# The first feed-forward layer over two tiles in float32r instead of one tile in three bf16 pieces, with new slots, a closing stage and smaller key stores

### What does this kernel compute?

```python
x = layernorm(x + attention(x))      # 16 query heads of 16, one shared key and value head, softmax over 512
x = layernorm(x + ffn(x))            # gelu(x @ T(W1).T + b1) @ T(W2).T + b2, hidden 1024, T(W) in {-1, 0, 1}
x = layernorm(x + ssm_cfc(x))        # B_all = norm(x) @ B_w.T + B_b, decayed cumsum over 512 positions,
                                     # then a gated recurrence: h = ff1*(1-t) + t*ff2, each from [state, h]
x = layernorm(x + quantised_linear(x))   # FP6 blocks of 32 for both operands
# T(w) = clip(round(w / mean|w|), -1, 1)
# recurrence per position: ff1, ff2 = tanh(cat @ w.T + b); t = sigmoid(0.1 * (cat @ ta.T) + cat @ tb.T + biases)
```

### What does the change do?

The first layer works on two tiles at once. `x1half` holds x1 of a pair as two float32r pieces, and each turn does half of the 1024 hidden columns for both tiles of a pair: 16 matmuls of 256 columns per turn. The second layer of a turn adds that half into the two tiles' 512 output columns; the sum of the first half goes into `x1b`, the second into `x2r`. So the sum comes a turn later, and `LEAD` changes: PAIRED -2, SUM -3, SSM -4, REC -8, OUT -9. GELU covers 256 columns per instruction, and the three DVE operations on the bf16 pieces become one. Every slot table is new; `OWN_AT` gives turns -1 to 7 tables of their own. The single turn after the attention is replaced by a closing stage (`CLOSING_AT`) four turns long, with 32 recurrence steps whose mixing DVE does instead of POOL, and the tail has 32 steps. LAST is no longer in column quarters. Of the keys only the 16 rows that are read later are stored: 16 transfers of 64 KB, not 4 of 512 KB.

```diff
-LEAD = dict(LOAD=4, X=3, Q=2, MAX=1, ATTN=0, FFN=-1, SSM=-2, REC=-6, OUT=-7)
+LEAD = dict(LOAD=4, X=3, Q=2, MAX=1, ATTN=0, FFN=-1, PAIRED=-2, SUM=-3, SSM=-4, REC=-8, OUT=-9)
 
 
 BANK_USES = (
-    dict(OT="FFN", ATT="FFN", PROJ="FFN", X1T="FFN", FFN1A="FFN", F2_0="FFN"),
-    dict(TURND="OUT", LAST="OUT", XT="X", Q="Q", OUT="OUT", TURNX="SSM", B="SSM", NM="MAX", FFN1B="FFN"),
+    dict(OT="FFN", ATT="FFN", PROJ="FFN", X1T="FFN", FFN1A="PAIRED", F2_0="PAIRED"),
+    dict(TURND="OUT", LAST="OUT", XT="X", Q="Q", OUT="OUT", TURNX="SSM", B="SSM", NM="MAX", FFN1B="PAIRED"),
 )
 
 
-PE_AT = dict(INPUT=0, F2_0=275, F2_1=280, F2_2=285, F2_3=285, F2_4=286, F2_5=288, F2_6=299, F2_7=302, TURND=279, LAST=322, XT=50, Q=12, OUT=128, OT=65, ATT=73, PROJ=90, TURNX=149, B=160, X1T=217, NM=204, FFN1A=247, FFN1B=249)
-ACT_AT = dict(OT=44, TURND=339, XT=104, Q=29, Q8=253, TURNX=196, ATT=145, X1T=230, GELUA=238, GELUB=239, X1=194, X2=178, X4=496)
-DVE_AT = dict(Q=23, X4R=362, X2R=52, OT=62, X3R=171, X3=239, QUANT=240, XN=148, LN1=157, BS=190, SCAN=236, ORDER=182, X1P=216, HLOA=240, NM=216)
-POOL_AT = dict(LN4=418, LN3=97, LN2=6, LNI=8, QIN=192, X2S=77, XD=214, X3B=193, LN1=15, X1B=116, STATES=165, HLOB=219)
-SP_AT = dict(MOVE=15, X2F=200, STORE=89, OUTST=406, XLD=59, NMPLACE=95)
+PE_AT = dict(INPUT=-5, F2_0=308, F2_1=319, F2_2=323, F2_3=323, F2_4=323, F2_5=333, F2_6=346, F2_7=349, TURND=317, LAST=375, XT=95, Q=4, OUT=158, OT=118, ATT=126, PROJ=137, TURNX=180, B=193, X1T=223, NM=217, FFN1A=240, FFN1B=242)
+ACT_AT = dict(OT=11, TURND=268, XT=15, Q=0, Q8=247, TURNX=96, ATT=25, X1T=221, GELUA=234, GELUB=242, X1=207, X2=221, X4=504)
+DVE_AT = dict(Q=20, X4R=327, X2R=42, ST2=44, OT=53, X3R=127, X3=235, QUANT=242, XN=81, LN1=82, BS=175, SCAN=209, ORDER=158, X1P=228, HLOA=274, NM=232)
+POOL_AT = dict(LN4=331, LN3=108, LN2=46, LNI=53, QIN=247, X2S=238, XD=253, X3B=161, LN1=95, X1B=198, STATES=121, HLOB=254)
+SP_AT = dict(MOVE=207, X2F=237, STORE=227, OUTST=508, XLD=217, NMPLACE=208)
...
+OWN_AT = {
+    -2: dict(
+    ),
+    -1: dict(
+        PE=dict(NM=71),
+        DVE=dict(NM=141),
+        SP=dict(NMPLACE=213),
+        BEAT=dict(PAIR=(-1, -1, -1, -1, -1, 54, 131, 206), MAX=(-1, -1, -1, -1, -1, -1, 132, 198)),
+    ),
...
+CLOSING_AT = dict(
...
...
+QUARTERED = ("INPUT", "Q", "OUT", "PROJ", "B")
 TAIL = dict(OUT=0, X3R=0, LN3=0, STATS3=1, X3=3, X3B=4, QMAX=4, QSCALE=5, QIN=6, Q8=7, XD=8, TURN=9, COPY=9, LAST0=10, LAST1=11, X4R=11, STATS4=12, LN4=12, X4=14, INPUT=1)
-TAIL_SSM = dict(F2=0, X2R=0, LN2=0, X2=2, X2S=2, XN=4, TURN=4, COPY=4, B=5, BS=5, SCAN=6)
...
-    FIRST, END = -LEAD["Q"], TILES - LEAD["FFN"]
+    FIRST, END = -LEAD["Q"], TILES - LEAD["SSM"]
     REC0, OUT0 = END + LEAD["REC"], END + LEAD["OUT"]
+    REC_CLOSING = TILES + LEAD["REC"]
+    HELD = 4
...
+    tables = dict(PE=PE_AT, ACT=ACT_AT, DVE=DVE_AT, POOL=POOL_AT, SP=SP_AT)
+    kinds = {}
+
+    def closing_tiles(engine, name, kind):
+
+        first = TILES + LEAD[kind] - tables[engine][name] // SLOTS
+        end = REC0 if name == "INPUT" else TILES
+        return range(first, min(first + END - TILES, end))
+
+    def closing(engine, name, kind):
+
+        if (engine, name) not in kinds:
+            ms = closing_tiles(engine, name, kind)
+            at = CLOSING_AT.get(engine, {}).get(name) or [SLOTS * i + tables[engine][name] % SLOTS for i in range(len(ms))]
+            assert len(set(at)) == len(ms) == len(at)
+            kinds[engine, name] = dict(zip(at, ms))
+        return kinds[engine, name]
+
+    def slots_of(n):
+
+        return range(SLOTS * (END - TILES if n == TILES else 1))
+
+    def gates_in(m):
+
+        return gate_bank if m <= REC_CLOSING else max_bank[m % 2]
+
+    def own(n):
+
+        return OWN_AT.get(n, {})
+
+    def place(engine, name, n):
+
+        return own(n).get(engine, {}).get(name, tables[engine][name] % SLOTS)
+
+    def tile_at(engine, name, kind, n, at):
+
+        if n == TILES:
+            return closing(engine, name, kind).get(at)
+        late = tables[engine][name] // SLOTS
         m = n - late + LEAD[kind]
-        return m if at == slot and live(m) and (kind not in ("X", "Q", "LOAD") or n - late >= 0) else None
-
-    def beat_at(name, at):
-
-        return BEAT_AT[name].index(at) if at in BEAT_AT[name] else None
+        return m if at == place(engine, name, n) and live(m) and (kind not in ("X", "Q", "LOAD") or n - late >= 0) else None
+
+    def beat_at(name, n, at):
+
+        if n == TILES:
+            slots = CLOSING_AT.get("BEAT", {}).get(name)
+            if slots is None:
+                slots = [SLOTS * i + slot for i in range(1 if name == "VALUES" else END - TILES) for slot in BEAT_AT["STEP" if name == "MIX" else name]]
+                if name == "MIX":
+                    slots = [slot - 1 for slot in slots[1:] + [SLOTS * (END - TILES)]]
+        else:
+            slots = own(n).get("BEAT", {}).get(name, BEAT_AT[name])
+        return slots.index(at) if at in slots else None
 
...
-        return 3 * min(j, STEPS * REC0) + 2 * max(j - STEPS * REC0, 0)
+        return 3 * min(j, STEPS * REC_CLOSING) + 2 * max(j - STEPS * REC_CLOSING, 0)
...
-        w1Tb = sb("w1Tb", [P, KT, F], BF16)
+        w1T = sb("w1T", [P, KT, F], F32R)
...
-        hseq = sb("hseq", [P, 2, STEPS, B])
+        hseq = sb("hseq", [P, HELD, STEPS, B])
...
-        x1b = sb("x1b", [P, D])
-        x1piece = sb("x1piece", [P, 3, KT, P], BF16)
-        x1rest = sb("x1rest", [P, KT, P])
-        x2r = sb("x2r", [P, D])
+        x1b = sb("x1b", [P, 2, 2, D])
+        x1half = sb("x1half", [P, 2, 2, KT, 2, P], F32R)
+        x2r = sb("x2r", [P, 2, D])
...
-            one_block(NB, range(END - TILES))
+            tile_time(NB, 0, TILES)
...
-                sp.dma_start(k_dram[r].rearrange("t c f -> (t c) f"), khalf[:, :, :].bitcast(F32).rearrange("p a s -> p (a s)")).then_inc(k_written, 16)
+                for t in range(TT):
+                    sp.dma_start(k_dram[r, t, 0:DK, :], khalf[32 * t:32 * t + DK, :, :].bitcast(F32).rearrange("p a s -> p (a s)")).then_inc(k_written, 16)
 
             def place_keys(r):
 
-                sp.wait_ge(k_written, 16 * (r + 1))
+                sp.wait_ge(k_written, 16 * TT * (r + 1))
                 sp.wait_ge(ones_set, 2 * r + 3)
                 settle(sp)
                 for at, g, piece in PLACES:
...
-            def in_quarters(out, weights, moving, start, stop):
-
+            def multiplied(name, out, weights, moving, start, stop):
+
+                if name not in QUARTERED:
+                    return pe.matmul(out(slice(0, P)), weights, moving, start=start, stop=stop, skip_group_check=True)
                 for q in range(0, P, 32):
-                    last = pe.matmul(out(q), weights[:, q:q + 32], moving, start=start, stop=stop, tile_position=(0, q), skip_group_check=True)
+                    last = pe.matmul(out(slice(q, q + 32)), weights[:, q:q + 32], moving, start=start, stop=stop,
+                                     tile_position=(0, q), skip_group_check=True)
                 return last
+
+            def turned_block(name, out, src):
+
+                if name not in QUARTERED:
+                    return pe.transpose(out(slice(0, P)), src, ident[:, :])
+                return multiplied(name, out, src, ident[:, :], True, True)
 
...
-                prev = hseq[:, m % 2, k - 1, :] if k else hseq[:, (m + 1) % 2, STEPS - 1, :]
+                prev = hseq[:, m % HELD, k - 1, :] if k else hseq[:, (m - 1) % HELD, STEPS - 1, :]
...
-            def second_layer(f):
-                pe.matmul(gen_bank[0][:, 0:D], hhi[:, f, :], w2T[:, f, :], start=(f == 0), stop=False, skip_group_check=True)
-                return pe.matmul(gen_bank[0][:, 0:D], hlo[:, f, :], w2T[:, f, :], start=False, stop=(f == FT - 1), skip_group_check=True)
+            def second_layer(j, i):
+
+                f, t = divmod(i, 2)
+                out = gen_bank[0][:, t * D:(t + 1) * D]
+                of_f = w2T[:, FT // 2 * (j % 2) + f, :]
+                pe.matmul(out, hhi[:, i, :], of_f, start=(i == 0), stop=False, skip_group_check=True)
+                return pe.matmul(out, hlo[:, i, :], of_f, start=False, stop=(f == FT // 2 - 1), skip_group_check=True)
+
+            def first_layer(j, bank):
+
+                p, half = divmod(j, 2)
+                for at in range(2):
+                    f = FT // 2 * half + 2 * bank + at
+                    for piece in range(2):
+                        for k in range(KT):
+                            last = pe.matmul(gen_bank[bank][:, at * 2 * P:(at + 1) * 2 * P], w1T[:, k, f * P:(f + 1) * P],
+                                             x1half[:, p % 2, piece, k, :, :].rearrange("p t s -> p (t s)"),
+                                             start=(piece + k == 0), stop=(piece + k == 2), skip_group_check=True)
+                return last
 
...
-                    m = mine(name, "FFN")
+                    m = mine(name, "PAIRED")
```

(115 more changed lines are left out.)

260 lines of the change are left out of this document (140 added, 120 removed).

### What did one profiled run look like?

How to read it: one execution, slowest core, us unless ns; L and a number is a source line. 1 busy time by engine, 2 the same in 40 slices (tenths; PEclk the granted TensorE clock), 3 DMA queues, 4 the chain that set the end, 5 groups by cost and what they waited for, 6 DMA issues and landing times.

```text
span 1769.6 us, 84556 instructions
## 1 busy us (share of the span) xinstructions
PE 1637.5 (93%) x35371; PEld 1189.0 (67%) x35371; DVE 1343.4 (76%) x2605; ACT 1293.2 (73%) x2601; POOL 1104.3 (62%) x3392
## 2 busy tenths in 40 slices
PE   5768999999999999999999999999999999999865
PEld 4535667677777777677777777777777767776643
DVE  5546778888788888888888888888888888887454
ACT  3437777788787888778887778887788877887521
POOL 5002346767677776676777767777677776767732
PEclk8879999999999999999999999999999999999875
DMA  9963334444244433444333444334443344431010
GB/s 239 203 93 54 60 58 62 74 72 69 51 72 73 73 66 58 67 73 72 70 61 62 74 72 69 61 62 74 71 71 61 62 71 71 73 58 32 18 29 20
DMA packets 133765, 125.18 MB, mean 71 GB/s; under 512 B 18965, under 2 KB 130633, under 8 KB 133385
## 3 DMA queue, kind: packets, MB, share of 16 engines
q1 hardware_dynamic: 129184, 119.50, 39.1%
q10 hardware_dynamic: 4200, 0.27, 0.2%
HBM read 33.73 MB, written 18.87 MB: 30 GB/s over the span
## 4 chain that ended last, share of the span: by engine, by line
PE 53%; POOL 15%; ACT 10%; issue 8%; DVE 4%; DMA 4%; SPq 4%; POOLq 0%; DVEq 0%; ACTq 0%
PE value_bank L772 11%; PE gen_bank L910 8%; PE score_banks L750 7%; PE gen_bank L598 6%; PE max_banks L590 6%; PE gate_bank L803 5%; ACT L1130 4%; ACT probs L1130 3%; PE gen_bank L819 3%; PE gate_bank L598 2%; POOL square L1613 2%; POOL rstd L1598 2%; DMA key_pieces<-khalf 2%; POOL diff L1717 2%; POOL hseq L1722 2%
## 5 line engine op out<-in xcount | busy, mean ns | idle before, releaser
L1186 DVE TENSOR_REDUCE nmax<-max_banks 128x2 f32<-128x1024 f32 x512 | 622.5, 1216 | 65.3 <-PE max_banks L592 61.3
L1130 ACT ACTIVATE probs<-score_banks 128x1024 f32<-128x1024 f32 x512 | 525.0, 1025 | 112.3 <-PE score_banks L752 96.3
L772 PE MATMUL value_bank<-probs,vaug 128*32 128x128 f32 x8192 | 327.3, 278 | 1.1 <-issue 1.1
L772 PEld LDWEIGHTS value_bank<-probs,vaug 128*32 128x32 f32 x8192 | 205.5, 110 | 90.6 <-issue 79.7
L590 PE MATMUL max_banks<-kaug,qaug 62*128 62x512 f32 x512 | 238.7, 466 | 24.8 <-DVE nmax L1186 15.7
L750 PE MATMUL score_banks<-qaug,kaug 64*128 64x512 f32 x512 | 237.6, 464 | 12.4 <-ACT probs L1130 7.8
L1717 POOL TENSOR_TENSOR diff<-gates 128x16 f32<-128x16 f32 x472 | 114.2, 242 | 212.3 <-ACT gates L1135 205.1
L592 PE MATMUL max_banks<-kaug,qaug 62*128 62x512 f32 x512 | 239.2, 467 | 0.4 <-issue 0.4
L752 PE MATMUL score_banks<-qaug,kaug 64*128 64x512 f32 x512 | 237.6, 464 | 0.0
L1135 ACT ACTIVATE gates<-gate_bank 128x48 f32<-128x48 f32 x472 | 99.0, 210 | 167.6 <-PE gate_bank L803 167.2
L803 PEld LDWEIGHTS gate_bank<-hseq,ghT 128*32 128x32 f32 x11328 | 159.1, 112 | 81.3 <-POOL hseq L1722 57.4
(11 more groups left out here) (234 smaller groups left out, 3540.6 us busy)
## 6 DMA issues: line engine op xcount, KB each, us to landing
qstage<-qhalf SPq DMA_DIRECT2D x384, 128.0 KB
qstage<-qhalf SPq DMA_DIRECT2D x128, 112.0 KB
xt<-in_L_attn_x SPq DMA_DIRECT2D x64, 128.0 KB
xk<-in_L_attn_x SPq DMA_DIRECT2D x16, 512.0 KB, 8.7
residual<-x2s SPq DMA_DIRECT2D x64, 128.0 KB
x2f<-residual SPq DMA_DIRECT2D x64, 128.0 KB
out<-x SPq DMA_DIRECT2D x64, 128.0 KB
qaug<-nmT SPq DMA_DIRECT2D x256, 8.0 KB, 1.8
```

What stands on the lines that cost most here:

```text
L772: last = pe.matmul(value_bank[32 * g:32 * g + 32, :].rearrange("p (k t) -> p k t", k=HG)[:, :, u * BLOCK_POS:(u + 1) * BLOCK_POS], vaug[:, ...
L1130: act.activation(probs[:, beat % 2, :, :], score_banks[:, :, :], ACT.Exp).then_inc(exp_done, 1)
L1186: dve.tensor_reduce(nmax[:, m % 2, at:at + 9:8], max_banks[:, :, :], AX_X, ALU.max, negate=True).then_inc(max_taken, 1)
```

### How long did it take before?

| | us |
|---|---|
| median of 3 runs | 1774.13 (1772.9 to 1775.65) |
| profiled execution, its own time | 1771.39 |
| its span in the trace | 1769.6 |
| PE busy | 1637.5 (93%) |
| DVE busy | 1343.4 (76%) |
| ACT busy | 1293.2 (73%) |
| POOL busy | 1104.3 (62%) |
| mean granted TensorE clock | 0.966 |

### What was predicted before the run?

The prediction took TensorE to bound the kernel between 400 and 1200 us. Its sum was 1774 - 71 (first layer) + 6 (deeper pipeline) - 3 (fewer key bytes) = 1706 us, with a range of 1686 to 1742 us.

### Faster or slower?

New time over old: 0.976, so faster.

The changed kernel takes 1731.68 us (median of 4 runs, 1726.17 to 1737.54) against 1774.66 us for the kernel before (4 runs). The ratio is 0.976 (95% interval 0.973 to 0.979). So it is faster by 43 us, where 68 us were forecast. Its profiled execution took 1731.95 us, with a span of 1730.2.

What follows compares the result with a forecast made beforehand.

Steps and rivals of the forecast that it cites:

- The step that TensorE is the bound, so that less of its work shortens the turn: Between 400 and 1200 us TensorE, busy 392 to 394 of every 400 us, was taken as the bound; less work shortens the tile.
- The step that GELU's fewer instructions only keep ACT from becoming the bound: In the feed-forward activation, two GELU instructions per bank instead of four were said to keep ACT, near 80%, from becoming the bound.
- The term of 16 matmuls at 0.118 us, 1.1 us less per turn, 71 us in all: First layer on TensorE: 1.9 us instead of 3.0 us per tile, so 71 us less over 64 tiles.
- The term of 6 us for the deeper pipeline: After the attention: recurrence 8 tiles behind, not 6, so the end takes about 121 us instead of 115, 6 us more.
- The forecast of 1.7 us per step: Closing stage after the attention: 32 closing steps with other work between them, estimated at 1.7 us.
- The term of 3 us for fewer key bytes: Key stores: half the bytes written, 1 MB less where DMA engines are 95% busy, giving some 3 us.
- The rival (slower, 1796 us, by lumps that stall the queues): New slots stall the in-order queues: one microsecond new idle per tile, closing steps 2.5 us, about 1796 us; slower had chance 0.07.

### Why the forecast of 1706 us was right in direction and too low by 26 us

The measured 1731.68 us lies inside the forecast range (1686 to 1742), but the two steps on what bounds a turn were wrong, and of the four terms of the sum the price of the deeper pipeline missed most. In the traces the attention stretch gave 64 us where 71 were forecast, the end cost 22.7 where 6 were, and of the 3 us less at the start nothing can be seen. That the first of these came near is in part luck: all of it had been put down to TensorE's matmuls, and with GELU cut back in the changed kernel the gain on the whole time was gone.

**The main cause.** The steady turn fell from 24.53 to 23.66 us because two limits that stood within a fraction of a microsecond of each other were both moved: TensorE's time for the first layer (3.03 to 2.07 us per turn) and the loop through ScalarE's GELU (four instructions of 128 columns per bank became two of 256, 1.15 to 0.85 us for bank 0 and 1.04 to 0.73 for bank 1). With one of them moved alone the turn meets the other. In the table, "narrow" GELU is four instructions of 128 columns per bank, "wide" two of 256. In the old order a wide instruction gives every second block of 128 hidden columns its neighbour's bias, and a piece left out is missing from the sum. The runs that show it:

| kernel | first layer on TensorE | GELU | ratio to before |
|---|---|---|---|
| before | 3.03 us | narrow | 1 |
| old order, third piece's matmuls left out | 2.31 us | narrow | 1.0019 (1.0004 to 1.0034) |
| old order, its VectorE operation left out too | 2.19 us | narrow | 0.9997 (0.9980 to 1.0014) |
| old order, GELU wide | 3.03 us | wide | 0.9935 (0.9907 to 0.9962) |
| old order, both | 2.19 us | wide | 0.9815 (0.9770 to 0.9860) |
| changed kernel with 24 matmuls per turn for 16 | 3.00 us | wide | 0.9999 (0.9984 to 1.0014) |
| changed kernel with GELU cut back | 2.07 us | narrow | 1.0034 (1.0003 to 1.0064) |
| changed kernel | 2.07 us | wide | 0.9759 (0.9726 to 0.9793) |

Put back the work of either of the two in the changed kernel and the gain is gone. Move both in the old order (third piece left out, GELU wide) and 1.9% of the 2.4% is there. That old order also lacks the changed kernel's later end, so the two do not make the whole of the shorter turn: the mean goes from 24.53 to 24.09 us with both in the old order and to 23.66 in the changed kernel, about half of the way, the median from 24.27 to 23.78 and 23.55, about two thirds. The remainder comes from the rest of the change, the new slots and the shorter VectorE work among it; two VectorE operations more in the changed kernel lengthened its turn by 0.1 us, and no run separates the others. GELU stands on the changed kernel's own chain of waits too (start us, us, what):

```profile
908.90 1.28 ACT L1248
...
910.20 0.85 ACT hT L1248 x2
...
911.07 0.63 ACT hhi L1253
911.70 0.73 ACT hT L1248 x2
...
912.48 1.08 PE gen_bank L726 x32
```

**The step that TensorE is the bound, so that less of its work shortens the turn.** This was wrong. It was read from PE busy 392 to 394 of every 400 us. With 16 of 48 matmuls left out in the old order the turn stayed (24.65 us for 24.53, the median 24.23 for 24.27), and PE's busy time fell to 384 of 400. The chain of waits in the kernel with the third piece left out on both engines passes through GELU and the query projection behind it, with a loop of 24.26 us, and not through the first layer's matmuls. A busy share near 98% says that TensorE is near a limit. It does not say how near the next limit stands. The Trainium skill, page Perfetto Trace Analysis, section Identifying the Most-Contended Engine, calls matmul busy share a poor measure of how close TensorE is to its roofline. The runs here agree: PE was 98% busy, and a third of the first layer's matmuls could be left out without gain.

**The step that GELU's fewer instructions only keep ACT from becoming the bound.** Also wrong, and the same mistake. ACT is busy 80% of these stretches, yet with GELU cut back in the changed kernel TensorE waited for its result 45 times in 45 turns, 0.76 us each, and the time went to 1.0034 of the old kernel's. An engine at 80% can be on the loop when its work comes in one piece (a 1.28 us table load, then both banks) between two users of one PSUM bank.

**The term of 16 matmuls at 0.118 us, 1.1 us less per turn, 71 us in all.** The right spacing and a small miss in size: 2.07 us instead of 1.9, so 0.95 us saved, and 0.87 on the turn. Over the attention stretch 64 us came. It came only because the GELU loop was moved along with it. With each matmul cut in two of 128 columns the first layer took 3.72 us and the kernel 1.0268 of the old one's time, so the pairing is what makes the float32r form pay. The Trainium skill, page TensorE: Matmul & The Clock Gate, section LDWEIGHTS, puts a load of 128 columns at 128 / 1.2 = 107 ns whatever its rows. The spacing of 0.116 us at half the columns lies near that figure and fits a load that sets the pace, which no run shows by itself. The bf16 loads of the old kernel do not fit the figure: they come every 0.063 us with their matmuls.

**The term of 6 us for the deeper pipeline.** It was mis-sized: 22.7 us. From the last exponential to the end went from 117.7 (read as 115) to 140.4 us (forecast 121). The 32 tail steps (46.6 us) and the last 20.4 us were as forecast. The closing stage was not: 7.4 us pass before its first step, and its 32 steps take 66 us, 2.06 us each, not 1.7. The changed kernel's own trace shows where the long steps come from. The longest, 6.47 us from gates to gates, in lines of the timelines of ACT, PE and DVE in order of time:

```profile
1609.24 0.21 ACT L1271 ACTIVATE gates<-gate_bank 128x48 f32<-128x48 f32 x1
...
1610.02 3.21 PE L960 MATMUL gen_bank<-x1half,w1T 128*128 128x256 f32 x16
...
1613.66 0.69 DVE L1492 TENSOR_TENSOR hlo<-hT,hhi 128x512 fp32r<-128x512 f32 x1 [2.44 <-ACT hhi L1253]
1614.27 0.17 DVE L1447 SCALAR_TENSOR_TENSOR diff<-gates 128x16 f32<-128x16 f32 x1
...
1615.71 0.21 ACT L1271 ACTIVATE gates<-gate_bank 128x48 f32<-128x48 f32 x1 [0.41 <-PE gate_bank L941]
```

The gates are ready at 1609.45, but VectorE mixes them (L1447) only behind `hlo`, for which it idles 2.44 us, and `hlo` waits for first layer, GELU and rounding. So in the closing stage the serial steps pay for the feed-forward work that they stand behind. The forecast of 1.7 us per step left 0.2 us over a tail step's 1.47 for all other work. The runs fit this: with 8 more matmuls per turn the stage grew from 73.3 to 76.2 us, with GELU cut back to 78.1, with each first-layer matmul cut in two to 81.6, and with two thirds of the steps' own matmuls left out it stayed at 73.8. These differences have the granted clock in them as well. It was 0.95 and 0.74 in the two parts of the stage in the changed kernel, 0.85 and 0.67 with the steps' matmuls left out, and 0.85 and 0.70 with GELU cut back. So how much of the 22.7 us a better order of the queues would give back is open. The last tile's states are begun at 1657.1 us and the first tail step's gates stand at 1663.2, so the recurrence and the last pair's chain end close together, and shortening one alone may give little.

**The term of 3 us for fewer key bytes.** Not seen. The first exponential came at 99.1 us in the changed kernel and 97.3 in the old one. Over the five other traces with the new key stores it lay between 95.6 and 97.1 us, and over the four with other old-store kernels between 96.4 and 100.7. The difference of the means, 96.6 with and 98.5 without, is within the spread of either. No run undid the key stores alone, so this part stays open within a few microseconds.

**The rival (slower, 1796 us, by lumps that stall the queues)** did not come: idle time between matmuls is 0.37 us per turn, against 0.41 before.

### What carries over to other kernels?

Before crediting a saving on the busiest engine, leave that work out in the old kernel and look whether the period moves. If it does not, the chain of waits of that run names the next limit, which the unchanged kernel's chain need not show. A stretch that one engine does in one piece between two users of the same buffer (here table load, GELU, rounding, GELU between two users of a PSUM bank) belongs to the period even at 80% busy, so fewer and wider instructions there can be worth as much as matmul time. Deepening a pipeline by two stages of serial steps has a price at the end: count the steps that then stand after the main work at what a step costs there, here 2.06 us and 7.4 us before the first one, and look in the tables for what stands in front of them in each queue. An estimate a little above a step of the tail, 1.7 us over 1.47, was too low.

### What did the runs show of the hardware that was not expected?

A float32r matmul of 128 columns took nearly as long as one of 256 (0.112 and 0.117 us from start to start by the median, each with a weight load of 0.19 us in the record), while bf16 of 128 columns took 0.056 us (0.063 by the mean). The same 16 blocks of columns cost 2.07 us in 16 matmuls and 3.72 us in 32.

GELU over 128 columns of PSUM took 0.365 us in the record and over 256 columns 0.465 us; back to back, four narrow ones took 1.15 us and two wide ones 0.85. The Trainium skill, page ScalarE: Activation LUTs, section What ACT_TABLE_LOAD costs, has 280 ns + 0.833 ns per column for an activation with a per-partition bias; an estimate by it is 387 and 493 ns. The trace is lower by about 6% in both, and by the difference of its two (0.100 us for 128 columns) 0.265 us of each is fixed, more than 128 columns cost, as by the page.

In the closing stage the granted clock differed from kernel to kernel: 0.95 and 0.74 in its two parts in the changed kernel, 0.85 and 0.67 in one execution with two thirds of the recurrence's matmuls left out. That leaving them out lowered it is not shown, as it was 0.85 and 0.70 with all of them in place and GELU cut back. So the profile's clock has to be read beside any saving on TensorE in such a stage.
